# Score products in two row halves of the array, and a projection spread over the last chunks

**Profiler page.** The page is one execution under the profiler, slowest core; times in us unless marked ns, Lnnn a source line. Parts: engine busy times, 40 slices in busy tenths (PEclk is TensorE's granted clock), DMA queues, the critical chain, the costliest instruction groups (busy, mean ns, idle before and its releaser), DMA issues.

```text
span 581.3 us, 12108 instructions
## 1 busy us (share of the span) xinstructions
PE 443.9 (76%) x3986; PEld 387.1 (67%) x3990; DVE 286.5 (49%) x1003; ACT 190.2 (33%) x498; POOL 180.8 (31%) x173
## 2 busy tenths in 40 slices
PE   6878774257464779999999428999988745999992
PEld 6865543137221579899989328999977634888992
DVE  3576969993779422222322163554554553332321
ACT  0245787551006043333333103225250101333330
POOL 3011012121007435555543324253511104344421
PEclk9997775555595999999999858688796655999997
DMA  8600004004200158788873370000000323598460
GB/s 288 218 7 9 10 6 167 1 2 126 80 1 4 34 165 202 205 214 224 211 197 69 42 267 1 0 2 2 1 3 1 121 61 94 172 300 267 127 192 16
DMA packets 35469, 59.72 MB, mean 103 GB/s; under 512 B 12432, under 2 KB 24896, under 8 KB 35296
## 3 DMA queue, kind: packets, MB, share of 16 engines
q1 hardware_dynamic: 26960, 47.57, 25.7%
q0 software_dynamic: 6896, 10.31, 9.4%
q10 hardware_dynamic: 1568, 1.29, 0.7%
HBM read 49.81 MB, written 8.89 MB: 101 GB/s over the span
## 4 chain that ended last, share of the span: by engine, by line
PE 56%; DVE 14%; issue 13%; DMA 8%; POOL 3%; ACT 3%; ACTq 1%; SPq 0%; DVEq 0%; POOLq 0%
PE psum L832 13%; PE psum L817 9%; PE psum L822 6%; PE psum L880 6%; PE psum L718 4%; DMA W<-in_f_w 3%; PE psum L739 3%; PE psum L534 2%; PE psum L770 2%; PE psum L933 2%; DMA XN<-y_rows 2%; PE psum L914 2%; POOL S L445 2%; PE psum L810 1%; DVE XN L1296 1%
## 5 line engine op out<-in xcount | busy, mean ns | idle before, releaser
L1115 ACT ACTIVATE R<-psum,later 128x128 f32<-128x128 f32 x258 | 71.6, 376 | 123.0 <-PE psum L822 122.9
L832 PE MATMUL psum<-W,R 128*128 128x192 f32 x516 | 94.8, 334 | 3.7 <-ACT R L1115 3.5
L832 PEld LDWEIGHTS psum<-W,R 128*128 128x128 f32 x516 | 82.7, 190 | 9.2 <-ACT R L1115 3.6
L1698 DVE TENSOR_TENSOR OB<-psum,R 128x192 f32<-128x192 f32 x43 | 15.4, 358 | 139.5 <-PE psum L832 139.5
L817 PE MATMUL psum<-XTG,W 128*128 128x128 f32 x516 | 66.8, 280 | 4.6 <-DMA W<-in_f_w 4.6
L817 PEld LDWEIGHTS psum<-XTG,W 128*128 128x128 f32 x516 | 62.5, 195 | 6.2 <-DMA W<-in_f_w 6.0
L479 POOL DMA_INDIRECT y_rows<-OB,sidx x26 | 41.3, 1589 | 57.0 <-DVE OB L1700 56.5
L465 POOL DMA_INDIRECT R<-x_rows,gidx x43 | 42.5, 988 | 46.9 <-DVE sidx L1651 29.3
L822 PE MATMUL psum<-XTG,W 64*128 64x128 f32 x516 | 41.1, 292 | 0.0
L880 PE MATMUL psum<-XT,awp 96*96 96x148 f32 x192 | 34.7, 353 | 3.4 <-DVE XT L953 3.4
L574 PE MATMUL psum<-XT,awp 96*96 96x296 f32 (+1 forms) x120 | 34.1, 437 | 4.0 <-ACT R L981 1.4
(11 more groups left out here) (241 smaller groups left out, 775.0 us busy)
## 6 DMA issues: line engine op xcount, KB each, us to landing
W<-in_f_w SPq DMA_DIRECT2D x57, 576.0 KB, 4.8
x_rows<-XN SPq DMA_DIRECT2D x2, 864.0 KB, 4.3
R<-in_patches SPq DMA_DIRECT2D x2, 768.0 KB, 8.2
R<-in_f_b SPq DMA_DIRECT2D x2, 768.0 KB, 5.5
awp<-in_a_wp SPq DMA_DIRECT2D x2, 576.0 KB, 13.5
R<-in_patches SPq DMA_DIRECT2D x1, 1152.0 KB, 13.2
y_rows<-zero SPq DMA_DIRECT2D x1, 864.0 KB, 17.7
y_rows<-H SPq DMA_DIRECT2D x1, 864.0 KB, 5.6
```

What stands on the lines that cost most here:

```text
L832: last = pe.matmul(PS[:, 6 + j, 0:D], HT[j][:, f, :], W2[j][:, f, :], start=(f == 0), stop=(f == FT - 1))
L1115: act.activation(HT[j][:, f, :], PS[:, 2 + 2 * j + f % 2, 128 * (f // 2):128 * (f // 2 + 1)], func, bias=bias[:, e, f:f + 1], scale=1.0).t ...
```

**Timings so far.**

- time, median of 3 runs: 589.14 us (583.36 to 589.74)
- the profiled execution: 583.1 us, span 581.3 us
- TensorE matmul, busy: 443.9 us (76%)
- VectorE, ScalarE, GpSimd, busy: 286.5, 190.2, 180.8 us
- the chain that ended last, TensorE's share: 56%
- the stretch of the chunks 372.0 to 423.4 us: five stretches of 10.0 to 10.4 us, granted clock 0.82 to 0.85
- 423.4 to 429.2 us: granted clock 1.00
- 429.2 to 457.2 us: granted clock 0.70

**Computes.**

```python
def _L1_attn_ref(x, w_attn, b_attn, w_proj, b_proj, rel_emb):
    ...
    qkv = x @ w_attn + b_attn
    q, k, v = jnp.split(qkv, 3, axis=-1)
    ...
    q = q * scale
    scores = jnp.einsum('bhid,bhjd->bhij', q, k)
    rel = rel_emb[:t]
    rel = jnp.concatenate([jnp.zeros_like(rel[:1]), rel], axis=0)[:-1]
    scores = scores + jnp.einsum('bhid,jd->bhij', q, rel)
    causal = jnp.tril(jnp.ones((t, t), dtype=bool))
    scores = jnp.where(causal, scores, -jnp.inf)
    probs = jax.nn.softmax(scores, axis=-1)
    y = jnp.einsum('bhij,bhjd->bhid', probs, v)
    y = y.transpose(0, 2, 1, 3).reshape(b, t, c)
    return y @ w_proj + b_proj
```

**Change tried.** Queries and keys are laid out so that each tile has 112 rows, of which rows 0 to 47 hold three heads and rows 64 to 111 the next three; the 16 rows between are zero weights. The score product of three heads uses 48 rows, and products of the two halves alternate into two banks, one bank for each half. The mask spreads each half over three heads instead of six. The projection of row tiles 0 to 2 follows the context of the last chunk but one, that of tiles 3 to 5 the last transposes, and tiles 6 to 9 follow the last context; VectorE takes the products in the same pieces, with moments and scaling between them.

```diff
 CK = 96
+QK = 112
+W_QKV = [6 * CK, 4 * QK + 2 * CK]
...
-        QBD1 = [carve(CT * 12, CK).rearrange("p (m b h n) -> p m b h n", m=2, b=BC, h=6) for _ in range(2)]
+        QBD1 = [carve(CT * 2 * HG, QK).rearrange("p (m b h n) -> p m b h n", m=2, b=BC, h=HG) for _ in range(2)]
...
-                    mask = hmask[:, :].unsqueeze(2).broadcast_to([CK, 6, N])
-                    pool.tensor_tensor(o[:, m, :, :, :], x.unsqueeze(2).broadcast_to([CK, BC, 6, N]),
-                                       mask.unsqueeze(1).broadcast_to([CK, BC, 6, N]), ALU.mult).then_inc(l["qbd_ready"], 1)
+                    mask = hmask[:, :].unsqueeze(2).broadcast_to([QK, HG, N])
+                    pool.tensor_tensor(o[:, m, :, :, :], x.unsqueeze(2).broadcast_to([QK, BC, HG, N]),
+                                       mask.unsqueeze(1).broadcast_to([QK, BC, HG, N]), ALU.mult).then_inc(l["qbd_ready"], 1)
...
             for c in range(NCH - 3, NCH):
+                if c == NCH - 1:
+                    rsqrt(3, (0,))
                 add_context(c)
-            rsqrt(3)
+            rsqrt(3, (1, 2))
...
-                    pe.wait_ge(l["cf_used"], 2 * NCH)
+                    pe.wait_ge(l["n_ready"], NCH)
                 for pos in range(p0, p1):
                     n = ORDER[1][pos]
                     if a == 0:
                         pe.wait_ge(l["ctx_ready"], (128 * n + 127) // (BC * NP) + 1 if n < NT - 1 else NCH + 1)
+                    else:
+                        pe.wait_ge(l["cf_used"], 2 * ((128 * n + 127) // (BC * NP) + 1 if n < NT - 1 else NCH))
...
-                for i in range(ST):
-
-                    b, g = i // (2 * NG) * 2 + i % 2, i % (2 * NG) // 2
-                    m = g // 2
-                    if i % 8 == 0:
-
-                        pe.matmul(PS[0:QR, base + i // 8, 0:8 * N], identb[0:QR, 0:QR],
-                                  causalb[:, :, :].rearrange("p i n -> p (i n)"), start=True, stop=False,
-                                  skip_group_check=True)
-                    last = pe.matmul(PS[0:QR, base + i // 8, N * (i % 8):N * (i % 8 + 1)],
-                                     q[:, m, b, HG * (g % 2):HG * (g % 2 + 1), :].rearrange("p h n -> p (h n)"),
-                                     k[:, m, CT * c + N * b:CT * c + N * (b + 1)], start=False,
-                                     stop=i % 8 == 7, skip_group_check=True)
+                for bank in range(2):
+                    pe.matmul(PS[0:QR, base + bank, 0:8 * N], identb[0:QR, 0:QR],
+                              causalb[:, :, :].rearrange("p i n -> p (i n)"), start=True, stop=False,
+                              skip_group_check=True)
+                for x in range(ST // 2):
+                    pair, m, odd = x // 4, x // 2 % 2, x % 2
+                    b = 2 * pair + odd
+                    for half in range(2):
+                        r = 64 * half
+                        last = pe.matmul(PS[0:QR, base + half, N * x:N * (x + 1)],
+                                         q[r:r + DH * HG, m, b, :, :].rearrange("p h n -> p (h n)"),
+                                         k[r:r + DH * HG, m, CT * c + N * b:CT * c + N * (b + 1)], start=False,
+                                         stop=x == ST // 2 - 1, skip_group_check=True)
...
-                            last = pe.matmul(PS[0:CK, bank, CT * j:CT * (j + 1)], aw[1][:, k, CK * m:CK * (m + 1)],
+                            w0, rows = QK * min(m, 4) + CK * max(m - 4, 0), QK if m < 4 else CK
+                            last = pe.matmul(PS[0:rows, bank, CT * j:CT * (j + 1)], aw[1][:, k, w0:w0 + rows],
                                              XT[:, k, CT * c:CT * (c + 1)], start=(k == 0), stop=(k == 1))
...
+                if c == NCH - 1:
+                    project(1, l, C1T, pw[1], 3, 6)
                 pe.wait_ge(l["v_act"], 2 * c + 2)
...
                 last.then_inc(l["ctx_done"], 1)
-            project(1, l, C1T, pw[1])
+                if c == NCH - 2:
+                    project(1, l, C1T, pw[1], 0, 3)
+            project(1, l, C1T, pw[1], 6)
...
+                if c == NCH - 1:
+                    take_products(3, 0, 3)
                 dve.wait_ge(l["pt_done"], c + 1)
...
-            layernorm(3)
+            take_products(3, 3, 4)
+            moments(3, 0)
+            take_products(3, 4, 6)
+            scale_rows(3, 0)
+            take_products(3, 6, 8)
+            moments(3, 1)
+            take_products(3, 8, 10)
+            moments(3, 2)
+            scale_rows(3, 1)
+            evacuate(3, 0)
+            scale_rows(3, 2)
+            evacuate(3, 1)
+            evacuate(3, 2)
```

More of the change, by code:

```diff
@@ L98, in fields @@
     return spans, at
-FIRST, NFIRST = fields(b_patch=D, scales=6, head_mask=6, pair_mask=2, image_mask=2, a0_bqkv=6, causal=N, ident=128)
+FIRST, NFIRST = fields(b_patch=D, scales=6, head_mask=HG, pair_mask=2, image_mask=2, a0_bqkv=6, causal=N, ident=128)
 LATER, NLATER = fields(a0_pb=D, a1_pb=D, f0_gw=2 * E, f1_gw=2 * E, f1_gb=E, expert_rank=E, f0_b1=E * FT, f1_b1=E * FT, a1_bqkv=6, rel=N, numbers=NN,
@@ L123, in build @@
         first, later = sb("first", [128, NFIRST]), sb("later", [128, NLATER])
-        awp = [sb(f"awp{l}", [CK, 8 * D]) for l in range(2)]
+        awp = [sb(f"awp{l}", [CK, 2 * W_QKV[l] + 2 * D]) for l in range(2)]
         def early(name, rows=128):
@@ L133, in build @@
         identb = sb("identb_s", [128, 128], bf16)
-        hmask, pmask, imask = early("head_mask", CK), early("pair_mask", CK), early("image_mask", 2 * N)
+        hmask, pmask, imask = early("head_mask", QK), early("pair_mask", CK), early("image_mask", 2 * N)
         causal = early("causal", QR)
@@ L144, in build @@
         gate_b = late("f1_gb")
[L145 to L148, removed]
+        aw = [awp[l][:, 0:2 * W_QKV[l]].rearrange("p (k n) -> p k n", k=2) for l in range(2)]
+        pw = [awp[l][:, 2 * W_QKV[l]:].rearrange("p (k n) -> p k n", k=2) for l in range(2)]
+        bqk = [early("a0_bqkv", CK), late("a1_bqkv", QK)]
+        rel = late("rel", QK)
         sc = early("scales")
@@ L214, in build @@
         C8 = R2[0:CK, 5328:5920].bitcast(i8).rearrange("p (m n) -> p m n", m=2)
-        QK1 = R2[0:CK, 0:4 * TOK].rearrange("p (m n) -> p m n", m=4)
+        QK1 = R2[0:QK, 0:4 * TOK].rearrange("p (m n) -> p m n", m=4)
         q0 = KP * D
@@ L912, in _ @@
                 for j in range(ST // 2):
-                    last = pe.transpose(PS[0:2 * N, 2 + j // NG, QR * (j % NG):QR * (j % NG + 1)],
+                    half, pair, m = j // 4, j // 2 % 2, j % 2
+                    g = 2 * m + half
+                    last = pe.transpose(PS[0:2 * N, 2 + pair, QR * g:QR * (g + 1)],
                                         probs[:, 2 * N * j:2 * N * (j + 1)], ident[0:QR, 0:QR])
@@ L1133, in take_qv @@
                     o = QK1[:, m, :] if m < 4 else VT1[:, m - 4, :]
-                    act.activation(o[:, CT * c:CT * (c + 1)], PS[0:CK, QKV1_BANKS[c > 0][0], CT * j:CT * (j + 1)], ACT.Identity,
-                                   bias=bqk[1][:, m:m + 1], scale=0.25 if m < 2 else 1.0).then_inc(l["qv_evac"], 1)
+                    rows = QK if m < 4 else CK
+                    act.activation(o[:, CT * c:CT * (c + 1)], PS[0:rows, QKV1_BANKS[c > 0][0], CT * j:CT * (j + 1)], ACT.Identity,
+                                   bias=bqk[1][0:rows, m:m + 1], scale=0.25 if m < 2 else 1.0).then_inc(l["qv_evac"], 1)
             def take_values(c):
@@ L1735, in take_kv @@
                 for j, m in enumerate(KV_TILES):
-                    x = PS[0:CK, QKV1_BANKS[c > 0][1], CT * j:CT * (j + 1)]
+                    x = PS[0:QK if m < 4 else CK, QKV1_BANKS[c > 0][1], CT * j:CT * (j + 1)]
                     if m < 4:
@@ L1740, in take_kv @@
                                                        x.rearrange("p (b n) -> p b n", n=N), bqk[1][:, m:m + 1],
-                                                       rel[:, :].unsqueeze(1).broadcast_to([CK, BC, N]), ALU.add, ALU.add)
+                                                       rel[:, :].unsqueeze(1).broadcast_to([QK, BC, N]), ALU.add, ALU.add)
                     else:
-                        ins = dve.tensor_scalar(VT1[:, m - 4, CT * c:CT * (c + 1)], x, bqk[1][:, m:m + 1], None, ALU.add)
+                        ins = dve.tensor_scalar(VT1[:, m - 4, CT * c:CT * (c + 1)], x, bqk[1][0:CK, m:m + 1], None, ALU.add)
                     ins.then_inc(l["kv_evac"], 1)
@@ L1799, in layouts, with apart @@
     out["a0_wp"] = np.concatenate([halves(w["L0_attn_qkv_w"].T), halves(w["L0_attn_proj_w"].T)], axis=1)
-    out["a1_wp"] = np.concatenate([halves(w["L1_attn_w_attn"]), halves(w["L1_attn_w_proj"])], axis=1)
+    def apart(m):
+        x = m.reshape(*m.shape[:-1], 12, DH * HG)[..., 0:8, :]
+        x = np.concatenate([x, np.zeros((*x.shape[:-1], 64 - DH * HG), np.float32)], axis=-1)
+        x = x.reshape(*m.shape[:-1], 4, 128)[..., 0:QK].reshape(*m.shape[:-1], 4 * QK)
```

(13 more changed lines are left out.)

**Effect.** The kernel now needs 4.8% less time.

The changed kernel took 555.79 us (median of 4 runs, 553.5 to 559.76), beside 586.25 us for the kernel before in the same runs: the ratio is 0.9518, with a 95% interval from 0.9466 to 0.957, or about 28 us of the span (581.3 to 553.3 us). Ratios here leave out the most disturbed executions, so they can differ a little from the quotient of two medians.

A forecast was written before the change was run, and what follows sets the result against it. TensorE was taken to set the pace in the second attention's loop, with weight loading bounding the score products. 589 - 9.7 (scores) - 6 (tail) gave about 573 us, 8 times in 10 between 565 and 582.

The forecast's parts named there:

- the score products: Second attention's loop: pairing in row halves takes a chunk's scores from 3.0 to about 1.8 us, about 9.7 us over eight chunks.
- the tail: After the loop: six of ten projected row tiles move ahead of the last context, ending near 450; 6 us net.
- the clock: Second attention's loop: no gain in the sum; a low clock appears only as the strongest way to a slower kernel, near 592 us.
- the ratio 0.59: From the experts: the same number of instructions takes 1.50 us over all rows and 0.89 us in alternating row halves.
- the wider query and key weights: Projections in the second attention: the widening costs nothing, since 148 columns stream behind 112 of weights.
- bring the low clock to every chunk: Loop: denser scores make four more chunks' projections 4.06 instead of 3.02 us, paired scores 3.6; near 592 us, slower by over 1% 0.04.
- 7 us less 1: Tail: ends some 7 us earlier, less 1 us for projections that now delay the last chunk; 6 us net.
- the price of a tile: Tail: three or four projected row tiles remain after the last context, about 1.4 us each by the first row.

**Why the prediction was wrong in size.**

The forecast was 573 us, 16 us faster; the kernel took 555.79 us, below the forecast range of 565 to 582 us, and became 28 us faster by the span. The direction was right, and two of its terms, the score products and the tail, were near. The third, the clock, it had put at nothing.

**The main cause.** With the score products issued in alternating row halves, TensorE stayed at 2.4 GHz (granted clock 1.00) through the last five chunks with projections. In the kernel before it fell to 1.2 GHz once in two chunks, within the unpaired scores or right behind them, and came back within the next projections. With every instruction of the changed kernel kept and only the order of the products changed, so that neighbours share a row half, the kernel took 585.74 us against 555.79: all of the gain gone, 9.5 us of it in the products and about 20 in the clock, which read 0.83 in the loop and 0.50 in the last chunks.

**The scores: right, a little small.** The forecast took the ratio 0.59 from a pair of row-half products in the experts and gave 9.7 us. Measured, a chunk's scores with their causal mask went from 3.27 us (at the full clock) to 1.93, 1.34 us, 10.7 us for eight chunks. The products alone went from 3.0 to 1.68 us, a ratio of 0.56. The Trainium skill, TensorEngine Tiling (Array Packing), section Key Properties, says that tiles work independently and can load weights and multiply in parallel; the trace agrees, since 8 products of one half alone took 1.68 us, as long as 16 in pairs. The forecast also had the wider query and key weights cost nothing: at the full clock a chunk's projections took 3.02 us with 96 and with 112 columns of weights.

**The clock: the step that failed.** The forecast named the clock only as a way to lose: denser scores would "bring the low clock to every chunk". Its own rows held the other reading: in the kernel before, the projections took 4.06 us in one chunk and 3.02 in the next, so some of the time in the loop was a low clock that could be won. The trace of the kernel before shows one such fall in the last instructions of the scores (1.64 us, elsewhere 1.50), through the transposes of the values (L891, elsewhere 0.33), the context (L933, elsewhere 1.16) and the transposes of the probabilities (L914, elsewhere 0.89), ahead of the projections of 4.06 us:

```profile
388.05 1.64 PE psum L718 x16
389.69 0.64 PE psum L891 x4
390.33 2.12 PE psum L933 x48
392.46 1.63 PE psum L914 x8
```

Summed over the loop of that trace, what ran slower than the same line at the full clock is 11.3 us: 6.1 in the projections, 1.9 in the transposes of the probabilities, 1.9 in the context, 0.6 in the transposes of the values, 0.7 in the scores. All of it went. The Trainium skill, TensorE: Matmul & The Clock Gate, section "What's actually happening", says that the throttled state is the default and that activity releases it. The trace agrees only in part: in the loop the clock fell during scores, context or transposes and rose during projections, but TensorE is busy without a pause in the profile both where the granted clock is 0.82 and where it is 1.00 (10.40 of 10.40 us each).

**The tail: right, a little small.** The forecast was 7 us less 1. Measured, the last context ends 2.1 us later after the context of the last chunk but two than before, and what follows it is 10.1 us shorter: 8.0 us. With the old tail put back alone the kernel took 564.41 us, 8.6 us more. The mis-sized piece is the price of a tile. The forecast read the ten projected tiles as running at the low clock and charged 1.4 us for each of the three or four left behind the last context. That holds for the first four of the trace before, at a granted clock of 0.50; its last four, at 1.00, took 0.78 us each:

```profile
448.41 3.12 PE L664 MATMUL psum<-awp,C1T 96*128 96x192 f32 x16 [0.53 <-DVE H L1322]
```

After the change the granted clock was 0.89 over the four tiles left. One of them ran while ScalarE and GpSimd still moved the last of the context, and the other three took 3.3 us.

**What was not in the sum.** A new wait of 0.9 us for the first normalization, and 0.8 us in the transposes of the values, 0.46 instead of 0.33 us each of six times. Together: 10.7 + 11.3 - 0.9 - 0.8 = 20.3 us, beside 20.2 measured to the end of the last context but two, and 8.0 for the tail.

**What holds the clock** is narrowed down, not settled. It isn't pairing as such: with the paired scores issued twice the kernel took 590.98 us, at a granted clock of 0.79, and even its four shortest executions (median 585.8 us) some 13 us more than the added work. It isn't the length of one score stretch alone: with unpaired scores in two pieces and the projections cut in two between them, it took 612.78 us, at 0.58, where the same products in one piece had left it at 585.74 us and 0.83. A short unpaired stretch, with half the products left out, mostly kept the clock, 0.96 in the loop, but lost it in one chunk and in the tail: the kernel took 561.81 us, so how densely the short stretch is filled seems to count too. What fits the rest is that light work between projections (scores, context, transposes) must stay short and projections must stay whole; that is argued from these runs, and how the pieces are weighed no run here shows.

**What to carry to other kernels.**

Where a line of the profile takes two different times in turn and the granted clock moves with it, price the low clock as a term of the sum, in both directions: here it was worth as much as the products that were shortened. Small products that stream few columns past their weights (here 37 past 111) are worth pairing in row halves, and the order of issue decides it, not the layout: with the new layout and the halves one after the other the whole gain was gone. Heavy products may not be filler to be scattered between light ones: in the one run that cut them up, the clock that whole stretches had given back was lost (0.58, 612.78 us).

**What was not expected of the hardware.**

- The same products at the same cost in instructions, in another order, moved the kernel by 30 us, two thirds of it outside the products.
- Cutting a chunk's 3.02 us of projections in two, with 1.7 us of unpaired scores between, slowed a half to as much as 3.3 us, and the kernel from 585.74 to 612.78 us.
- 16 score instructions in one half of the rows took 1.68 us, 105 ns each, more than the 94 ns of those over 96 rows; 32 in one half and then the other took 2.87 us, 90 ns each.
- The four transposes of the values that follow the scores took 0.46 instead of 0.33 us in every run with scores in 64-row halves at the full clock, paired or not. The Trainium skill, TensorEngine Tiling (Array Packing), section Key Properties, says that a change of tiling mode drains TensorE, which would fit; no run isolated it.
